# A three-part decoder layer on one core: order of ScalarE's work in round 8, and the last tile finished by column halves

## The edit

In round 8 ScalarE does `log_part` and `decays` of tile 7's second write ahead of the copy of the adapters' rows (`axT`); in the rounds before, its order stays. In round 9 TensorE does the adapters' second product for the first column half as soon as `axT` is copied, ahead of the second half's kernel products, and signals it by itself. VectorE finishes the last tile by halves, and each half is stored by a DMA of its own (256 KB instead of 512 KB).

```diff
@@ -640,9 +640,11 @@
                 if i >= 3:
                     store_out(i - 3)
                 load_adapters(i - 1)
-            for i in (NT - 2, NT - 1):
-                store_out(i)
-            sp.wait_ge(out_stored, 16 * NT + 16)
+            store_out(NT - 2)
+            for h in range(2):
+                sp.wait_ge(out_ready, NT + 1 + h)
+                sp.dma_start(out[T - P:T, h * 512:(h + 1) * 512], out_t[:, h * 512:(h + 1) * 512]).then_inc(out_stored, 16)
+            sp.wait_ge(out_stored, 16 * NT + 32)
 
 
         @block.gpsimd
@@ -1074,17 +1076,20 @@
                     low_turned(i - 1)
                 if first:
                     decays(0, i)
+                if second and not first:
+                    log_part(1, i - 1)
+                    decays(1, i - 1)
                 if dense:
                     act.wait_ge(axT_mm, i - 1)
                     act.activation(axT[0:R2, :], psum[0:R2, 5, 0:P], ACT.Copy).then_inc(axT_ready, 1)
                 if first:
                     act.wait_ge(h2T_mm, i + 1)
                     turned(h2T, 6, h2T_ready)
-                if second:
+                if second and first:
                     log_part(1, i - 1)
                 if first:
                     read_turned(i)
-                if second:
+                if second and first:
                     decays(1, i - 1)
                 if first:
                     gate(i, 0)
@@ -1603,7 +1608,11 @@
             gated(1)
             to_dense(0)
             run_rounds(dve, round_)
-            finish(NT - 1)
+            dve.wait_ge(out_stored, 16 * NT)
+            for h in range(2):
+                half = slice(h * 512, (h + 1) * 512)
+                dve.wait_ge(f_mm, NT + 1 + h)
+                dve.scalar_tensor_tensor(out_t[:, half], psum[:, 4 + h, :], 1.0 / F_GAIN, x1[:, NT - 1, half], ALU.mult, ALU.add).then_inc(out_ready, 1)
 
 
         @block.tensor
@@ -2014,7 +2023,11 @@
                                            start=(k == 0), stop=(k == 1))
                     mm.then_inc(gu_mm, 1)
 
+            def adapters(h):
+                return pe.matmul(psum[:, 4 + h, :], axT, lora_bt[0:R2 + 1, h * 512:(h + 1) * 512], start=False, stop=True)
+
             def round_(i, u, first, second, dense, done):
+                last = not first and not second
                 if first:
                     pe.wait_ge(mlp_ready, 2 * i + 1)
                     pe.wait_ge(yT_ready, i + 1)
@@ -2056,6 +2069,8 @@
                     read_2(i)
                 if dense:
                     pe.wait_ge(axT_ready, i - 1)
+                    if last:
+                        adapters(0).then_inc(f_mm, 1)
                     dense_hi(1, range(KC))
                 if first:
                     turn_read(i)
@@ -2065,9 +2080,9 @@
                     gate_up(i, 0)
                 if dense:
                     dense_lo(1, range(5, KC))
-                    for h in range(2):
-                        mm = pe.matmul(psum[:, 4 + h, :], axT, lora_bt[0:R2 + 1, h * 512:(h + 1) * 512], start=False, stop=True)
-                    mm.then_inc(f_mm, 1)
+                    if not last:
+                        adapters(0)
+                    adapters(1).then_inc(f_mm, 1)
 
             pe.wait_ge(xo_copied, XI)
             pe.wait_ge(kern_loaded, 16 * 3)
```

## What the kernel has to compute

```python
x = x + attention(layernorm(x))                    # 32 heads, sign weights
# second sublayer, on its 4-wide state (B, L, 16, 16, 4), called twice (after its attention, after its MLP)
def rat_write(res, y, wod_w, wab_w, wab_b, du_w, du_b):
    o_d = y @ wod_w.T
    A_B = y @ wab_w.T + wab_b
    out, delta_low = o_d[..., :H], o_d[..., H:]
    delta = softplus(delta_low @ du_w.T + du_b)
    A_neg = -softplus(A_logit)                     # A_logit, B_proj, B_skip: columns of A_B
    A_bar = exp(delta * A_neg)
    B_bar = (A_bar - 1.0) / (A_neg - 1e-5) * B_proj
    return hs * [A_bar, 1] + out * [B_bar, delta * B_skip]
# third sublayer
n = layernorm(x)
x = x + n @ kernel + bias + (n @ A_eff.T) @ B_eff.T + (n @ A_shared.T) @ B_shared.T
```

## The kernel as it stood

| view | PE | VectorE | ScalarE | GpSimd | granted clock |
|---|---|---|---|---|---|
| whole span, busy | 834.6 (88%) | 648.4 (69%) | 418.0 (44%) | 305.9 (32%) | 0.934 |
| 900 to 909 us, busy | 7.93 | 2.44 | 2.06 | 0.00 | 1.00 |
| 909 to 924 us, busy | 9.79 | 12.58 | 1.26 | 4.26 | 0.86 |
| 924 to 946 us, busy | 16.31 | 2.51 | 1.36 | 0.00 | 0.81 |

### Its profile

How to read it: one execution, slowest core, us unless ns; L and a number is a source line. 1 busy time by engine, 2 the same in 40 slices (tenths; PEclk the granted TensorE clock), 3 DMA queues, 4 the chain that set the end, 5 groups by cost and what they waited for, 6 DMA issues and landing times.

```text
span 945.8 us, 15035 instructions
## 1 busy us (share of the span) xinstructions
PE 834.6 (88%) x5594; PEld 450.7 (48%) x5594; DVE 648.4 (69%) x1348; ACT 418.0 (44%) x819; POOL 305.9 (32%) x297
## 2 busy tenths in 40 slices
PE   4899689999999999899996778877799999999977
PEld 2675233333343333356664323236556656656633
DVE  7865367787887874467786667435678778679661
ACT  4466415676676767223343356533232332332310
POOL 2000004676676767310100135342232232232210
PEclk9899799999999999999997578768799999999997
DMA  8664522141322222111225431110001001001011
GB/s 329 235 231 137 167 73 90 60 111 47 108 79 77 88 67 96 57 45 42 79 68 167 182 97 59 47 43 17 1 1 47 16 30 45 10 35 34 7 38 45
DMA packets 75625, 75.78 MB, mean 80 GB/s; under 512 B 37493, under 2 KB 63877, under 8 KB 74918
## 3 DMA queue, kind: packets, MB, share of 16 engines
q1 hardware_dynamic: 74998, 68.77, 23.8%
q10 hardware_dynamic: 560, 6.12, 1.7%
HBM read 53.56 MB, written 21.04 MB: 79 GB/s over the span
## 4 chain that ended last, share of the span: by engine, by line
PE 67%; DVE 11%; ACT 7%; DMA 5%; SPq 4%; issue 4%; POOL 2%; POOLq 0%; DVEq 0%; ACTq 0%; PEldq 0%
PE psum L1625 6%; PE psum L1707 6%; PE psum L2013 6%; PE psum L1988 5%; PE psum L1758 5%; PE psum L1747 5%; PE psum L1949 4%; PE psum L1815 4%; PE psum L1822 3%; PE psum L1768 3%; PE psum L1915 3%; DMA ops<-q_scr 2%; SPq L536 2%; PE psum L1893 2%; PE psum L2001 2%
## 5 line engine op out<-in xcount | busy, mean ns | idle before, releaser
L1271 DVE TENSOR_REDUCE m_neg<-psum 128x1 f32<-128x512 f32 x256 | 164.5, 682 | 43.6 <-PE psum L1707 41.6
L911 ACT ACTIVATE region_x<-psum 128x512 f32<-128x512 f32 x256 | 140.8, 596 | 64.0 <-PE psum L1747 63.8
L679 POOL TENSOR_TENSOR region_p<-region_x 128x2048 f32<-128x2048 f32 x32 | 145.3, 4539 | 42.0 <-ACT region_x L911 25.7
L1707 PE MATMUL psum<-ops 96*128 96x512 f16 x256 | 97.0, 387 | 13.1 <-DMA ops<-q_scr 11.8
L1747 PE MATMUL psum<-ops 98*128 98x512 f16 x256 | 95.7, 381 | 1.7 <-ACT region_x L911 1.5
L1625 PE MATMUL psum<-region_x,region_w 128*128 128x512 f16 x320 | 77.0, 398 | 3.0 <-ACT region_w L849 3.0
L1707 PEld LDWEIGHTS psum<-ops 96*128 96x128 f16 x256 | 24.8, 97 | 93.5 <-DVE m_neg L1271 64.0
L2013 PE MATMUL psum<-ynT,region_w 128*128 128x128 f32 x512 | 63.5, 288 | 6.3 <-ACT ynT L1055 6.3
L1758 PE MATMUL psum<-region_x,v_g 128*32 128x512 f32 x512 | 67.8, 604 | 0.0
L2013 PEld LDWEIGHTS psum<-ynT,region_w 128*128 128x128 f32 x512 | 61.9, 203 | 10.0 <-ACT ynT L1055 10.0
L1815 PE MATMUL psum<-sign_o_all,region_a 128*128 128x512 f16 x256 | 60.2, 387 | 4.3 <-DVE region_p L1338 2.8
(11 more groups left out here) (236 smaller groups left out, 1485.4 us busy)
## 6 DMA issues: line engine op xcount, KB each, us to landing
ops<-q_scr SPq DMA_DIRECT2D x48, 128.0 KB, 2.6
region_a<-in_x SPq DMA_DIRECT2D x8, 512.0 KB, 8.5
region_a<-in_w_q SPq DMA_DIRECT2D x8, 512.0 KB, 7.1
region_w<-in_w_o SPq DMA_DIRECT2D x8, 512.0 KB, 4.0
region_w<-in_kern SPq DMA_DIRECT2D x16, 256.0 KB, 2.9
kern_scr<-region_w SPq DMA_DIRECT2D x32, 128.0 KB, 1.9
region_p<-in_x SPq DMA_DIRECT2D x8, 512.0 KB, 3.6
region_a<-kern_scr ACTq DMA_DIRECT2D x1, 4096.0 KB
```

Of the source, the lines that this page charges most:

```text
L679: pool.tensor_tensor(pair_sum[:, n], prob_a[:, 2 * n], prob_a[:, 2 * n + 1], ALU.add).then_inc(pair_ready, 1)
L911: act.activation(prob_a[:, kt, j, :], psum[:, (0, 4, 5)[(16 * i + n) % 3], :], ACT.Exp, scale=A_SCALE).then_inc(p_ready, 1)
L1271: dve.tensor_reduce(m_neg[:, i % 3, n:n + 1], psum[:, 1 + (16 * i + n) % 3, :], AX_X, ALU.max, negate=True).then_inc(s_max, 1)
L1707: pe.matmul(psum[:, 1 + (16 * i + n) % 3, :], qa_op[u][0:A_MAX, j, qt * P:(qt + 1) * P], k_op[u][0:A_MAX, :], start=True, stop=True).then_ ...
```

## On the chip

The kernel now needs 0.6% less time.

Over 20 runs each the kernel before took 948.19 us and the changed one 942.87 us, both medians; the ratio is 0.994 with a 95% interval of 0.9919 to 0.9961, that is 3.7 to 7.7 us less. The ratio leaves out two slow runs of the changed kernel, 951.86 and 953.50 us. The profiled execution took 938.07 us, its span is 936.3 us.

The account below looks back on a forecast made before the run. The prediction took the end as a serial chain, from the logarithms to round 9's dense work, its worth hanging on the clock. Sum: 3.5 - 1.8 + 0.6 + 0.7 = 3.0 us less, so 946.2 us; range 941.5 to 949.0.

Parts of the forecast that it names:

- The wait for the logarithms shrinks by about 3.1 us: Round 8: the logarithms end near 906.4 us, VectorE goes on about 3.1 us earlier, tile 7's turn starts near 919.1.
- The later copy of the adapters' rows costs 0.1 us at most: Round 8: the copy moves behind the decays, to about 909.7 us, where TensorE first wants it; cost 0.1 us at most.
- Round 9's first product starts 3.5 us earlier, held by the load of its weights: Round 9: weights still loading between 921 and 922 us let the first adapter product start near 921.8, not 925.4: 3.5 us.
- The clock drops all the same, for as long as before, and gives back 1.8 us: Round 9: dense work runs at half speed for 8.2 us instead of 4.6, which gives back 1.8 us.
- Halved addition 0.6 us, halved store 0.7 us: At the end: VectorE adds half the columns, 0.6 us less; the last DMA moves 256 KB, not 512, about 0.7 less.
- The other case of the forecast: Round 9: the clock stays up, nothing is given back, 2.3 us come on top; 7.1 us less, 942.1 us; no chance given.

## Looking back

### Why the prediction was nearly right, and what it missed

The forecast was 3.0 us less, with 946.2 us as the likeliest time. The measured median is 942.87 us against 948.19, ratio 0.994 (0.9919 to 0.9961), inside the stated range. It is 0.6% faster; the forecast had given 0.37 to more than 0.5% and 0.59 to a change within 0.5%. Measured in the traces from the turn of tile 6 in round 8 to the end, the kernel is 4.28 us shorter (41.29 us against 45.57).

**The main cause is that ScalarE no longer makes the logarithms wait.** Before, their input was ready at 905.37 us, but ScalarE's program stood at the adapters' copy (L1079) until 908.31, and everything behind the logarithms (L1019, L1021), VectorE's and GpSimd's second write, the layer norm and tile 7's turn, is one serial chain:

```profile
908.31 0.27 ACT L1079 ACTIVATE region_w<-psum 64x128 f32<-64x128 f32 x1 [5.78 <-PE psum L2048]
908.49 0.44 ACT L1019 ACTIVATE region_w<-region_w 128x304 f32<-128x304 f32 x1
908.96 0.46 ACT L1021 ACTIVATE region_w<-region_w 128x304 f32<-128x304 f32 x1
```

With the logarithms ahead of the copy and nothing else changed, tile 7's turn came 18.90 us after tile 6's instead of 21.99, and the stretch to the end took 42.38 us instead of 45.57: 3.19 of the 4.28 us. The Trainium skill (PSUM — Partial Sum Buffer, section Engine vs sequencer instructions) says that ScalarE's queue is strictly first in, first out; the trace agrees, with ScalarE idle for 5.78 us ahead of that copy, over the last three of which the logarithms could have run.

Point by point:

- *The wait for the logarithms shrinks by about 3.1 us.* Right: VectorE's wait went from 4.15 us to 1.08, the turn came 3.09 us earlier.
- *The later copy of the adapters' rows costs 0.1 us at most.* Right, it cost nothing: the second half's kernel products began 9.71 us after tile 6's turn in both kernels (909.94 - 900.23 before, 904.72 - 895.01 after). TensorE takes them up only when it is through with its earlier products, by when the copy is done (904.16 + 0.26 = 904.42).
- *Round 9's first product starts 3.5 us earlier, held by the load of its weights.* The cause was right, the size a little off: 3.01 us. The landing had been guessed from the last microsecond in which the DMA rows show bytes moving; the wait ended about half a microsecond later (22.12 us after tile 6's turn, where 21.6 had been forecast). With this load left out, the product started 21.45 us after tile 6's turn instead of 22.12, and the copy of the turned tile on ScalarE was then the last wait. In the changed kernel tile 6's store moves bytes in the same microseconds; whether it slows the load was not tested.
- *The clock drops all the same, for as long as before, and gives back 1.8 us.* **This is the step that failed.** The clock did drop, as forecast, but TensorE's work from the first product to the last matmul took 16.04 us against 16.14: nothing was given back. The forecast had moved the work and kept the low stretch where it was, with its length of 10.2 us. Its start did stay (19.75 us after tile 6's turn, 19.53 before), but its end came 3.2 us earlier, 26.57 us after tile 6's turn instead of 29.77: the stretch was 6.8 us long, and ended 7.7 us after TensorE's restart with tile 7's turn, where before it had ended 7.8 us after it. So 4.45 us of the dense work ran at half speed, where 8.2 had been forecast and 4.64 did before, and the early start was kept whole.
- *Halved addition 0.6 us, halved store 0.7 us.* Right: 0.53 and 0.64. With the halves alone and ScalarE's old order the stretch from tile 6's turn to the end was 1.30 us shorter than before.

With the measured sizes the sum is 3.01 + 0.10 + 0.53 + 0.64 = 4.28 us, 0.45% of the time, against 3.0 in the forecast: 0.5 us less from the start of round 9, 1.9 more from the clock, 0.1 less from the halves. The medians differ by 5.3 us, and the interval reaches down to 3.7; the six traces differ by up to 7.3 us before the changed part begins (tile 6's turn at 895.01 to 902.33). So the changed part explains the gain within what the timing can resolve, and the last microsecond of the medians is not traced to anything. Of the 3.3 us between the forecast 946.2 and the measured 942.87, 1.0 is the time of the kernel before (949.19 in three runs, 948.19 in twenty), 1.3 is this sum, and 1.0 is that rest.

The low clock is what remains: with 17 matmuls put into the changed kernel's two gaps it stayed at 1.00, and the same stretch took 39.11 us, 2.18 less than the changed kernel. The other case of the forecast, a clock that stays up by itself with 942.1 us, did not come; that the measured median lies next to its time is chance, made up of the terms above.

Moving the decays ahead of the copy is worth nothing here: with only the logarithms moved the turn of tile 7 came after the same 18.90 us. The decays wait for GpSimd's product, which ended at 907.98 us in that kernel, and ScalarE was through with the copy at 907.97.

### What to carry to other kernels

In an engine with a fixed order, look at the tail of the program apart from the steady rounds: an order that costs nothing in the steady rounds can be the critical wait in the last ones. In the kernel before VectorE waited for the second write's logarithms only once from 720 us on, in round 8:

```profile
DVE sp_b L1474 <- ACT region_w L1021: 4.1, 1, 4.1
```

When a gap ahead of a block shrinks, don't take the end of the low-clock stretch as fixed: in the traces here it came 7.4 to 7.8 us after TensorE's restart. For a change of half a per cent, compare the traces from a common event just ahead of the change; whole runs of the kernel before scattered from 941.10 to 955.13 us.

### What the runs showed of the hardware

The low stretch came in two lengths in the five traces in which the clock fell in round 9. Its ends are worked out from the means of the 1 us stretches of the granted clock; those of the last two rows are, in order:

```profile
919.00:920.00 1.00, 0.87 (x6) 0.61 0.39 69
...
926.00:927.00 1.00, 1.00 (x6) 0.98 0.00 0
```

```profile
920.00:921.00 1.00, 0.77 (x5) 0.53 0.00 0
...
926.00:927.00 1.00, 1.00 (x4) 0.55 0.00 0
```


| kernel | TensorE idle from | turn starts | clock low | length | turn to full clock |
|---|---|---|---|---|---|
| before | 917.00 | 922.22 | 919.76 to 930.00 | 10.2 | 7.8 |
| halves alone | 919.10 | 924.29 | 921.48 to 931.72 | 10.2 | 7.4 |
| changed | 911.78 | 913.91 | 914.76 to 921.58 | 6.8 | 7.7 |
| logarithms alone | 916.39 | 918.52 | 919.22 to 926.04 | 6.8 | 7.5 |
| no last load | 917.26 | 919.39 | 920.06 to 926.90 | 6.8 | 7.5 |

Where TensorE restarted 5.2 us after it fell idle the clock was low for 10.2 us, where it restarted after 2.1 us for 6.8. In the last three it fell 0.7 to 0.9 us after TensorE had started again: work that has begun did not keep the clock from falling. Full clock came back 7.4 to 7.8 us after the turn and 4.3 to 5.0 us after round 9's first product, so the traces hardly tell which of the two it follows. That it follows the restart is what five traces show; no run here varied the gap alone, so it is not shown as a rule.
